# A mixture-of-experts kernel on one core: the plain float32 work of each turn of TensorE gathered into one run ahead of the down products

## The chip, the cores and the metric

The kernel runs on one core of one Trainium2 chip. The metric is the device time of one execution in microseconds, the median of the runs. Engine names are those of the profile: PE (TensorE), PEld (its weight loads), DVE (VectorE), ACT (ScalarE), POOL (GpSimd), SP (SyncE, which here only issues DMAs).

## The reference

8 x 1024 tokens of width 256 pass through a layer norm and a gated block, with a residual, and then through a second layer norm and a mixture of 8 experts of which each token uses 2, with a residual again. All in float32:

```python
# block 1, on the normalised x (D = 256, N = 16)
delta = softplus(x @ W1.T + b1)
Bm = x @ W2.T + b2
Cm = x @ W3.T + b3
dB = einsum('bld,bln->bldn', delta, Bm)
h = x[..., None] * dB
y = einsum('bln,bldn->bld', Cm, h)
# block 2, on the normalised result (E = 8, F = 512, TOP_K = 2)
probs = softmax(x @ router_kernel_DE)
weights, indices = top_k(probs, TOP_K)
norm_weights = softmax(weights)
act = silu(einsum('BSD,EDF->BSEF', x, kernel_gating_EDF))
up = einsum('BSD,EDF->BSEF', x, kernel_up_EDF)
down = einsum('BSEF,EFD->BSED', act * up, kernel_down_EFD)
out = einsum('BSED,BSE->BSD', down, full_weights_BSE)
```

## The kernel before, in words

The 8192 tokens are 64 columns of 128, taken in 32 **pairs** of columns. Block 1 and the routing of a pair go through stages: layer norm, transposes and products (`first_transposes`, `products`), softplus and gating, the second norm, transposes and router products (`second_transposes`, `logit`), the choice of two experts, and the places of the rows (`ranking`). Each row is then scattered into DRAM, sorted by expert. Block 2 runs over 135 **tiles** of 128 sorted rows of one expert (`TILES`): load the tile, transpose it (`transpose_x`), gate and up products (`gate_up`), silu, product (`fuse`), transpose h (`transpose_h`), down products (`down`), scale by the routing weight (`scale_y`), and add the rows to the output by an indirect DMA.

Two kinds of matmul matter. The expert weights and their inputs are split into a high and a low float32r part, and three products (high x high, high x low, low x high) replace one float32 product: `down` issues 12 matmuls of 256 columns, `gate_up` 12 of 512. The transposes, `products`, `logit` and both pair transposes are plain float32; in the trace each plain matmul that isn't a transpose has two entries, so the 4 products of a pair are 8. The bias of `products` is a float32r matmul of a row of ones (L1061).

The first 8 rounds (`fill`) do pairs only, while the weights come in. Then comes the main loop over **turns** t, one tile in each, and every four turns (i = 0 to 3) one pair advances through all its stages: in turn i = 0 PE does the pair's `products`, in i = 1 `ranking`, in i = 2 `second_transposes`, in i = 3 `logit` and `first_transposes`. The order of each engine's work is written out by hand (the functions `slot` of each engine, and the loop at the end of PE's). Engines run their lists in order and wait on semaphores. Turn t of PE before: `transpose_h(t-1)`, `down(t-2)`, `transpose_x(t+2)`, the pair's part, `gate_up(t+1)`. Turn t of ACT: `high_h(t-1)`, `scale_y(t-2)`, `high_x(t+2)`, the pair's part, `silu(t+1)`. The waits that the prediction speaks of:

- `high_h(k)` (L583) writes `ht`, of which there is one, so it waits until `down(k-1)` has read the one before (`down_done`); `low_h` on DVE (L883) follows it, and `transpose_h(k+1)` and `down(k)` wait for that.
- `scale_y(k)` (L591) reads the expert's number from a table into a register first (L586), and then waits for `down(k)`.
- In turns with i = 0, ACT's pair part is the softplus and the exponentials between two loads of its function table (L637, L656): Ln, Exp, `exp_logits`, `softplus_1` to `softplus_3` (L641 to L547). Only behind the second table load stands `silu(t+1)` (L578).
- `silu(k)` empties PSUM bank `gate`, of which there is one, and `gate_up(k+1)` waits for that (`act_done`, L1125) before its first matmul (L1128).
- SP loads tile t+3 in turn t, once POOL has kept the row numbers of the tile before (`ids_kept`, L421).

`products(s)` waits for `xt1_done`; its result is read by `softplus_1`. A pair has its `products` in the main loop from t = 0 (pair 6) to t = 100 (pair 31), in 26 turns.

Of the kernel before, what the change touches and what calls it, by code (L numbers as in the profile page):

```python
# [6 lines left out]
DC = D // P  # L7
TOKENS = 8 * 1024
COLS = TOKENS // P
G = 2  # L10
PAIRS = COLS // G
N = 16
NZ = D + 2 * N
# [12 lines left out]
TILES = TOP_K * TOKENS // P + E - 1  # L26
# [11 lines left out]
def moe_program(nc, x_in, wz_in, bz_in, router_in, gate_up_in, down_in, out):  # L38
# [13 lines left out]
    def place(name, shape, dt):  # L52
        size = 1
        for s in shape[1:]:
            size *= s
        size *= 2 if dt == bf16 else 4
        t = nc.alloc_sbuf_tensor_at(name, shape, dt, offset=at[0])
        at[0] += -(-size // 32) * 32
        return t
# [7 lines left out]
    start = at[0]  # L67
# [4 lines left out]
    start = at[0]  # L72
# [11 lines left out]
    wz = place("wz", [P, DC, NZ], f32)  # L84
    bz = place("bz", [P, NZ], f32r)
    ones_row = place("ones_row", [P, P], f32r)
# [4 lines left out]
    xt = place("xt", [P, G, DC, P], f32)  # L91
# [48 lines left out]
    with ctx:  # L140
# [3 lines left out]
        z = ctx.enter_context(nc.psum_tensor("z", [P, G, 512], f32))  # L144
# [105 lines left out]
        def need(eng, semaphore, value):  # L250
            if value > 0:
                eng.wait_ge(semaphore, value)
# [11 lines left out]
        def stages(s):  # L264

            return s + 2 in ALL_PAIRS, s + 1 in ALL_PAIRS, s in ALL_PAIRS, s - 1 in ALL_PAIRS, s - 2 in ALL_PAIRS
# [9 lines left out]
        def table_slot(k):  # L276

            return min(FROM + k // TURNS, SLOTS) - FROM + 1

        with nc.Block() as block:  # L280
# [199 lines left out]
            def _(eng):  # L480
# [10 lines left out]
                def flat(a):  # L491
                    return a.rearrange("p g n -> p (g n)")
# [77 lines left out]
                def high_x(k):  # L570
                    eng.wait_ge(tx_done, k + 1)
                    need(eng, up_done, k - 1)
                    A.activation(flat(xg_t[:, k % 2, 0]), xbank, ACT.Copy).then_inc(xh_done, 1)
# [6 lines left out]
                def high_h(k):  # L580
                    eng.wait_ge(th_done, k + 1)
                    need(eng, down_done, k)
                    A.activation(flat(ht[:, 0]), hbank, ACT.Copy).then_inc(hh_done, 1)  # L583

                def scale_y(k):
                    expert = eng.value_load(table[0:1, 0, k:k + 1], min_val=0, max_val=E - 1)  # L586
                    eng.wait_ge(down_done, k + 1)
                    eng.wait_ge(ids_kept, k + 1)
                    if k >= 2:
                        eng.wait_ge(*added_at(k - 2))  # L590
                    A.activation(yt[:, k % 2], ybank, ACT.Copy,  # L591
                                 scale=idw[:, k % 8, bass.ds(expert + 1, 1)].bitcast(f32)).then_inc(y_ready, 1)
# [33 lines left out]
                def slot(s, i, t):  # L626
                    measures, enters, first, second, third = stages(s)
                    if 1 <= t <= TILES:
                        high_h(t - 1)
                    if 2 <= t:  # L630
                        if t == 2 or (t - 2) % TURNS == 0:
                            eng.wait_ge(tabled, table_slot(t - 2))
                        scale_y(t - 2)
                    if t + 2 < TILES:
                        high_x(t + 2)
                    if i == 0 and (first or second or third):
                        A.preload_act_table_set("natural_log_exp_and_others")  # L637
                        if merged(s):
                            eng.wait_ge(stats1, s + 2)
                            eng.wait_ge(stats2, s)  # L640
                            own.mark(A.activation(ln[:], mv[:, :, :, 1], ACT.Ln, bias=EPS))  # L641
                            own.wait()
                            A.activation(y0[:], ln[:], ACT.Exp, scale=-0.5).then_inc(rs12, 1)
                        elif second:
                            eng.wait_ge(stats2, s)
                            rsqrt(1, rs2)
                        if third:
                            exp_logits(s)
                        if first:
                            made = softplus_1(s)  # L650
                            made = softplus_2(made)
                        if third:
                            exp_gap(s)
                        if first:
                            softplus_3(made)
                        A.preload_act_table_set("silu_and_others")  # L656
                    if i == 1 and second:
                        norm_x2(s)
                    if i == 2:
                        if enters:  # L660
                            norm_x(s)
                        if second:
                            copy_xt2(s)
                    if i == 3 and enters:
                        copy_xt1(s)
                    if t + 1 < TILES:
                        silu(t + 1)
# [381 lines left out]
            def _(eng):  # L1049
                T = nc.tensor  # L1050
# [4 lines left out]
                def products(s):  # L1055

                    eng.wait_ge(xt1_done, s + 1)
                    need(eng, z_free, s)
                    for c in range(G):
                        zc = z[:, c, 0:NZ]  # L1060
                        T.matmul(zc, ones_row[:], bz[:], start=True, stop=False, skip_group_check=True)  # L1061
                        for k in range(DC):
                            last = T.matmul(zc, xt[:, c, k], wz[:, k], start=False, stop=k == DC - 1,  # L1063
                                            skip_group_check=True)
                    last.then_inc(z_done, 1)

                def ranking(s):
# [30 lines left out]
                def first_transposes(s):  # L1098
                    eng.wait_ge(xn1, G * (s + 2))
                    if s < FROM:  # L1100
                        need(eng, xt1_done, s + 1)
                    else:
                        eng.wait_ge(xt2_done, s)
                    for c in range(G):
                        for k in range(DC):
                            last = T.transpose(x1_bank(s)[:, c, k], xn[:, c, k * P:(k + 1) * P], ident[:])
                    last.then_inc(t1_done, 1)
# [32 lines left out]
                def down(k, e):  # L1140
                    hi = down_hi[:, bass.ds(e, 1), :].rearrange("p a n -> p (a n)")
                    lo = dlo[:, k % 2]
                    eng.wait_ge(hl_done, k + 1)
                    need(eng, y_ready, k)
                    for c in range(FC):
                        w = slice(c * D, (c + 1) * D)
                        T.matmul(ybank, ht[:, 0, c], hi[:, w], start=c == 0, stop=False, skip_group_check=True)  # L1147
                        T.matmul(ybank, ht[:, 1, c], hi[:, w], start=False, stop=False, skip_group_check=True)  # L1148
                    eng.wait_ge(dlo_in[k % 2], 16 * (k // 2 + 1))
                    for c in range(FC):  # L1150
                        w = slice(c * D, (c + 1) * D)
                        last = T.matmul(ybank, ht[:, 0, c], lo[:, w], start=False, stop=c == FC - 1,  # L1152
                                        skip_group_check=True)
                    last.then_inc(down_done, 1)
# [13 lines left out]
                experts = {}  # L1168
# [10 lines left out]
                for t in range(TILES + 2):  # L1179
                    s, i = FROM + t // TURNS, t % TURNS  # L1180
                    measures, enters, first, second, third = stages(s)
                    if t + 1 < TILES:
                        experts[t + 1] = expert_of(t + 1)
                    if 1 <= t <= TILES:
                        transpose_h(t - 1)
                    if t >= 2:
                        down(t - 2, experts[t - 2])
                    if t + 2 < TILES:
                        transpose_x(t + 2)
                    if i == 0 and first:  # L1190
                        products(s)
                    if i == 1 and third:
                        ranking(s)
                    if i == 2 and second:
                        second_transposes(s)
                    if i == 3:
                        if second:
                            logit(s)
                        if enters:
                            first_transposes(s)  # L1200
                    if t + 1 < TILES:
                        gate_up(t + 1, experts[t + 1])

# [31 lines left out]
```

## Time and profile before

| | |
|---|---|
| time, median of 3 runs | 944.6 us (941.98 to 945.34) |
| the profiled execution: time, span | 941.52 us, 939.5 us |
| busy: PE, PEld | 822.6 us (88%), 718.1 us (76%) |
| busy: DVE, ACT, POOL | 524.4 us (56%), 531.9 us (57%), 410.9 us (44%) |
| mean granted TensorE clock | 0.943 |
| chain that ended last | PE 74%, ACT 7%, DMA 7%, issue 4%, DVE 4%, POOL 2% |

The span is the time from the first to the last instruction; the time of the execution holds 2 us more around it. Busy time is the sum of instructions' durations, overlaps counted once. Starts are recorded; the ends of matmuls are modelled, so the time that a matmul takes in a stream is read from one start to the next. The main loop runs from about 140 us to 925 us.

### The profile page before, as it was taken

Reading aid. Unit: us, or ns where it says so; the run is one execution under the profiler, and the core shown is the slowest. Engines: PE = TensorE matmul, PEld = TensorE weight load, DVE = VectorE, ACT = ScalarE, POOL = GpSimd, SP = SyncE. Lnnn points to the kernel's source line nnn. Section 1 sums busy time; section 2 is a strip of 40 time slices with the busy share of each in tenths; the row PEclk is TensorE's granted clock in tenths of the full one; section 3 lists DMA queues with packets and bytes.
Section 4 is the critical chain, followed back from the end, with each engine's and each line's share of the span. In section 5 each row is a group of like instructions: output and inputs, shape, how many; then the busy total and the mean of one; then the engine's idle time right before and its main releaser. Section 6 shows DMA issues by size and latency. Waiting matters only on the chain.

```text
span 939.5 us, 20314 instructions
## 1 busy us (share of the span) xinstructions
PE 822.6 (88%) x5010; PEld 718.1 (76%) x5010; DVE 524.4 (56%) x2113; ACT 531.9 (57%) x1086; POOL 410.9 (44%) x465
## 2 busy tenths in 40 slices
PE   0255529999999999999999999999999999799993
PEld 0133428888888888888888888888888888688882
DVE  0735535666666666666666666666666655333331
ACT  1564536666666666666666666666666654334431
POOL 3434532444444444444444444444444444433332
PEclk9865559999999999999999999999999999999997
DMA  9433433777777776767767676667767676666663
GB/s 373 165 123 102 149 112 100 181 181 181 182 178 179 182 182 182 179 177 179 182 181 182 180 181 178 177 176 178 178 175 178 162 183 174 164 176 161 164 159 67
DMA packets 78080, 160.70 MB, mean 171 GB/s; under 512 B 10258, under 2 KB 45076, under 8 KB 76820
## 3 DMA queue, kind: packets, MB, share of 16 engines
q1 hardware_dynamic: 51236, 115.94, 40.9%
q0 software_dynamic: 25584, 35.08, 20.9%
q10 hardware_dynamic: 1152, 8.39, 2.2%
q8 instruction: 49, 0.80, 0.3%
q14 instruction: 59, 0.48, 0.2%
HBM read 111.46 MB, written 49.00 MB: 171 GB/s over the span
## 4 chain that ended last, share of the span: by engine, by line
PE 74%; ACT 7%; DMA 7%; issue 4%; DVE 4%; POOL 2%; SPq 2%; ACTq 1%; POOLq 0%; DVEq 0%
PE gate L1128 7%; PE ybank L1152 6%; PE ybank L1148 6%; PE ybank L1147 6%; PE gate L1130 6%; PE gate L1129 6%; PE up L1130 6%; PE up L1128 6%; PE up L1129 6%; PE hbank L1137 6%; PE z L1063 5%; PE xbank L1113 3%; PE routing L1094 2%; DMA down_raw<-down_in 2%; POOL sorted_rows L442 2%
## 5 line engine op out<-in xcount | busy, mean ns | idle before, releaser
L429 POOL DMA_INDIRECT out<-yt,idw x135 | 212.9, 1577 | 400.0 <-ACT yt L591 275.3
L879 DVE TENSOR_TENSOR h<-h,up 128x512 f32<-128x512 f32 x135 | 92.9, 688 | 204.7 <-ACT h L578 199.9
L578 ACT ACTIVATE h<-gate 128x512 f32<-128x512 f32 x135 | 80.7, 598 | 190.2 <-PE hbank L1137 186.7
L442 POOL DMA_INDIRECT sorted_rows<-rows,pos x128 | 126.6, 989 | 53.4 <-issue 41.8
L1147 PE MATMUL ybank<-down_hi,ht 128*128 x540 | 145.3, 302 | 1.6 <-DVE ht L883 1.6
L1148 PE MATMUL ybank<-down_hi,ht 128*128 x540 | 134.0, 281 | 0.0
L583 ACT ACTIVATE ht<-hbank 128x512 fp32r<-128x512 f32 x135 | 80.6, 597 | 89.9 <-PE ybank L1152 89.9
L1128 PE MATMUL gate<-gate_up_hi,xg_t 128*128 x270 | 122.4, 453 | 8.0 <-ACT h L578 6.0
L883 DVE TENSOR_TENSOR ht<-hbank,ht 128x512 fp32r<-128x512 f32 x135 | 92.9, 688 | 38.4 <-ACT ht L583 36.8
L1130 PE MATMUL gate<-gate_up_hi,xg_t 128*128 x270 | 107.2, 397 | 0.0
L1129 PE MATMUL gate<-gate_up_lo,xg_t 128*128 x270 | 107.1, 397 | 0.0
L1128 PE MATMUL up<-gate_up_hi,xg_t 128*128 x270 | 106.5, 394 | 0.0
L1130 PE MATMUL up<-gate_up_hi,xg_t 128*128 x270 | 106.5, 394 | 0.0
L1129 PE MATMUL up<-gate_up_lo,xg_t 128*128 x270 | 105.8, 392 | 0.0
L1147 PEld LDWEIGHTS ybank<-down_hi,ht 128*128 128x128 f32 x540 | 102.0, 189 | 1.8 <-issue 1.8
L1148 PEld LDWEIGHTS ybank<-down_hi,ht 128*128 128x128 f32 x540 | 102.3, 189 | 0.0
L1152 PE MATMUL ybank<-dlo,ht 128*128 128x256 f32 x540 | 86.5, 283 | 0.0
L1063 PE MATMUL z<-wz,xt 128*128 128x288 f32 x256 | 82.9, 455 | 0.0
L1137 PE MATMUL hbank<-ident,h 128*128 128x128 f32 x540 | 80.9, 272 | 1.5 <-DVE ht L883 1.5
L1137 PEld LDWEIGHTS hbank<-ident,h 128*128 128x128 f32 x540 | 67.1, 140 | 19.2 <-DVE ht L883 1.7
L591 ACT ACTIVATE yt<-ybank,idw 128x256 f32<-128x256 f32 x135 | 64.0, 474 | 29.6 <-issue 18.6
L421 POOL COPY idw<-xg 128x9 int32<-128x9 int32 x135 | 70.1, 519 | 11.2 <-DMA xg<-sorted_rows 11.0
(130 smaller groups left out, 1575.9 us busy)
## 6 DMA issues: line engine op xcount, KB each, us to landing
dlo<-down_low SPq DMA_DIRECT2D x135, 512.0 KB, 4.0
xg<-sorted_rows SPq DMA_DIRECT2D x135, 132.5 KB, 2.6
gate_up_raw<-gate_up_in ACTq DMA_DIRECT2D x8, 1024.0 KB, 14.8
x<-x_in SPq DMA_DIRECT2D x32, 256.0 KB, 3.9
out<-x SPq DMA_DIRECT2D x32, 256.0 KB, 4.5
down_raw<-down_in SPq DMA_DIRECT2D x8, 512.0 KB, 4.6
down_low<-dlo SPq DMA_DIRECT2D x8, 512.0 KB, 2.9
out<-yt,idw POOLq DMA_INDIRECT x135, 4.0
```

The lines of the kernel that those rows point to most:

```text
L429: eng.indirect_dma_start(out, bass.IndirectOffsetOnAxis(idw[:, k % 8, 0:1].bitcast(u32), 0), yt[:, k % 2], None, compute_op=ALU.add).then_ ...
L442: eng.indirect_dma_start(sorted_rows, bass.IndirectOffsetOnAxis(pos[:, p % 2, k, c:c + 1], 0), rows[:, p % 2, c, :], None).then_inc(scatte ...
L879: V.tensor_tensor(h[:], h[:], up, ALU.mult).then_inc(h_done, 1)
L883: V.tensor_tensor(ht[:, 1].rearrange("p c n -> p (c n)"), hbank, ht[:, 0].rearrange("p c n -> p (c n)").bitcast(f32), ALU.subtract).then_i ...
L1063: last = T.matmul(zc, xt[:, c, k], wz[:, k], start=False, stop=k == DC - 1, skip_group_check=True)
L1128: T.matmul(bank, xg_t[:, k % 2, 0, c], hi[:, w], start=c == 0, stop=False)
L1129: T.matmul(bank, xg_t[:, k % 2, 0, c], lo[:, w], start=False, stop=False)
L1130: last = T.matmul(bank, xg_t[:, k % 2, 1, c], hi[:, w], start=False, stop=c == DC - 1)
L1137: last = T.transpose(hbank[:, c * P:(c + 1) * P], h[:, c * P:(c + 1) * P], ident[:])
L1147: T.matmul(ybank, ht[:, 0, c], hi[:, w], start=c == 0, stop=False, skip_group_check=True)
L1148: T.matmul(ybank, ht[:, 1, c], hi[:, w], start=False, stop=False, skip_group_check=True)
L1152: last = T.matmul(ybank, ht[:, 0, c], lo[:, w], start=False, stop=c == FC - 1, skip_group_check=True)
```

## The change

Three edits. In the loop of PE, `down(t-2)` moves from behind `transpose_h(t-1)` to behind the pair's part, so that a turn is `transpose_h(t-1)`, `transpose_x(t+2)`, the pair's part, `down(t-2)`, `gate_up(t+1)`. In `products` the two bias matmuls move behind the eight entries of the plain products. In ACT's `slot`, `high_x(t+2)` moves ahead of `scale_y(t-2)`. No instruction is added or removed, and no wait changes.

```diff
--- before.py
+++ after.py
@@ -627,12 +627,12 @@
                     measures, enters, first, second, third = stages(s)
                     if 1 <= t <= TILES:
                         high_h(t - 1)
+                    if t + 2 < TILES:
+                        high_x(t + 2)
                     if 2 <= t:
                         if t == 2 or (t - 2) % TURNS == 0:
                             eng.wait_ge(tabled, table_slot(t - 2))
                         scale_y(t - 2)
-                    if t + 2 < TILES:
-                        high_x(t + 2)
                     if i == 0 and (first or second or third):
                         A.preload_act_table_set("natural_log_exp_and_others")
                         if merged(s):
@@ -1057,11 +1057,12 @@
                     eng.wait_ge(xt1_done, s + 1)
                     need(eng, z_free, s)
                     for c in range(G):
-                        zc = z[:, c, 0:NZ]
-                        T.matmul(zc, ones_row[:], bz[:], start=True, stop=False, skip_group_check=True)
                         for k in range(DC):
-                            last = T.matmul(zc, xt[:, c, k], wz[:, k], start=False, stop=k == DC - 1,
-                                            skip_group_check=True)
+                            T.matmul(z[:, c, 0:NZ], xt[:, c, k], wz[:, k], start=k == 0, stop=False,
+                                     skip_group_check=True)
+                    for c in range(G):
+                        last = T.matmul(z[:, c, 0:NZ], ones_row[:], bz[:], start=False, stop=True,
+                                        skip_group_check=True)
                     last.then_inc(z_done, 1)
 
                 def ranking(s):
@@ -1183,8 +1184,6 @@
                         experts[t + 1] = expert_of(t + 1)
                     if 1 <= t <= TILES:
                         transpose_h(t - 1)
-                    if t >= 2:
-                        down(t - 2, experts[t - 2])
                     if t + 2 < TILES:
                         transpose_x(t + 2)
                     if i == 0 and first:
@@ -1198,6 +1197,8 @@
                             logit(s)
                         if enters:
                             first_transposes(s)
+                    if t >= 2:
+                        down(t - 2, experts[t - 2])
                     if t + 1 < TILES:
                         gate_up(t + 1, experts[t + 1])
 
```

PE, a turn with i = 0 of the main loop before, from the transposes of h to the first gate matmul (`hbank` is written by `transpose_h`, `ybank` by `down`, `xbank` by `transpose_x`, `z` by `products`, `gate` by `gate_up`):

```order
L1137 MATMUL hbank<-ident,h 128x128 x4
L1147 ISA
L1147 MATMUL ybank<-down_hi,ht 128x256
L1148 MATMUL ybank<-down_hi,ht 128x256
...
L1152 MATMUL ybank<-dlo,ht 128x256 x4
L1113 MATMUL xbank<-ident,xg 128x128 x2
L1061 MATMUL z<-bz,ones_row 128x288
L1063 MATMUL z<-wz,xt 128x288 x2
L1061 MATMUL z<-bz,ones_row 128x288
L1063 MATMUL z<-wz,xt 128x288 x2
L1128 ISA
L1128 MATMUL gate<-gate_up_hi,xg_t 128x512
```

The same turn now (its lines have new numbers: L1138 is the old L1137, L1114 the old L1113, and so on):

```order
L1138 MATMUL hbank<-ident,h 128x128 x4
L1114 MATMUL xbank<-ident,xg 128x128 x2
L1061 MATMUL z<-wz,xt 128x288 x4
L1064 MATMUL z<-bz,ones_row 128x288 x2
L1148 ISA
L1148 MATMUL ybank<-down_hi,ht 128x256
L1149 MATMUL ybank<-down_hi,ht 128x256
...
L1153 MATMUL ybank<-dlo,ht 128x256 x4
L1129 ISA
L1129 MATMUL gate<-gate_up_hi,xg_t 128x512
```

The transposes of x and the pair's products now stand ahead of `down`, and `gate_up` follows `down` directly.

ACT, the start of its turn with i = 0 before (L583 is `high_h`, L586 and L591 `scale_y`, L573 `high_x`):

```order
L583 ACTIVATE ht<-hbank 128x512
L586 TENSOR_LOAD table
L586 ISA x2
L591 ISA
L591 ACTIVATE yt<-ybank,idw 128x256
L573 ACTIVATE xg_t<-xbank 128x256
L637 ACT_TABLE_LOAD
```

The same turn now:

```order
L583 ACTIVATE ht<-hbank 128x512
L573 ACTIVATE xg_t<-xbank 128x256
L586 TENSOR_LOAD table
L586 ISA x2
L591 ISA
L591 ACTIVATE yt<-ybank,idw 128x256
L637 ACT_TABLE_LOAD
```

`high_x` now stands between `high_h` and the register load of `scale_y`; everything from the table load on stands where it stood.

## Rows read from the trace of the kernel before

**Rows 1.** Window of the pair turns: length; busy PE, PEld, DVE, ACT, POOL; granted clock; DMA.

```profile
167.50:762.00 594.50, 590.35 (x3749) 522.33 (x3747) 381.65 (x1618) 386.75 (x797) 279.01 (x326) 1.00 0.70 178
```

**Rows 2.** Waits in 170 to 760 us: in total, times, longest.

```profile
ACT h L578 <- PE hbank L1137: 119.3, 74, 2.8
...
PEld gate L1128 <- issue: 6.4, 25, 0.7
```

**Rows 3.** Timeline of PE, an i = 0 turn into the next: start, duration, instruction.

```profile
523.57 0.64 PE L1152 MATMUL ybank<-dlo,ht 128*128 128x256 f32 x4
524.05 0.38 PE L1113 MATMUL xbank<-ident,xg 128*128 128x128 f32 x2
...
524.40 1.13 PE L1063 MATMUL z<-wz,xt 128*128 128x288 f32 x4
...
525.51 1.13 PE L1063 MATMUL z<-wz,xt 128*128 128x288 f32 x4
526.26 0.61 PE L1128 MATMUL gate<-gate_up_hi,xg_t 128*128 x1
526.71 0.40 PE L1129 MATMUL gate<-gate_up_lo,xg_t 128*128 x1
...
529.23 0.60 PE L1137 MATMUL hbank<-ident,h 128*128 128x128 f32 x4
529.58 0.37 PE L1147 MATMUL ybank<-down_hi,ht 128*128 x1
529.78 0.29 PE L1148 MATMUL ybank<-down_hi,ht 128*128 x1
...
531.62 0.49 PE L1128 MATMUL gate<-gate_up_hi,xg_t 128*128 x1
```

**Rows 4.** Timeline of ACT, the same stretch.

```profile
524.31 0.60 ACT L583 ACTIVATE ht<-hbank 128x512 fp32r<-128x512 f32 x1 [0.83 <-PE ybank L1152]
525.05 0.47 ACT L591 ACTIVATE yt<-ybank,idw 128x256 f32<-128x256 f32 x1
525.42 0.37 ACT L573 ACTIVATE xg_t<-xbank 128x256 fp32r<-128x256 f32 x1
525.81 1.28 ACT L637 ACT_TABLE_LOAD   x1
...
530.78 0.60 ACT L578 ACTIVATE h<-gate 128x512 f32<-128x512 f32 x1
```

**Rows 5.** Timeline of ACT, another pair's turn i = 1.

```profile
697.66 0.60 ACT L578 ACTIVATE h<-gate 128x512 f32<-128x512 f32 x1
698.15 0.59 ACT L583 ACTIVATE ht<-hbank 128x512 fp32r<-128x512 f32 x1
698.63 0.48 ACT L591 ACTIVATE yt<-ybank,idw 128x256 f32<-128x256 f32 x1
```

**Rows 6.** Timeline of PE there.

```profile
698.50 0.49 PE L1128 MATMUL gate<-gate_up_hi,xg_t 128*128 x1 [0.66 <-ACT h L578]
```

**Rows 7.** Timeline of DVE, the stretch of rows 3.

```profile
527.66 0.17 DVE L756 TENSOR_TENSOR chosen<-picked 128x16 bf16<-128x16 f32 x1
```

**Rows 8.** Timeline of SP's DMA issues, turn i = 3: load of the tile transposed at 524.05.

```profile
519.49 0.33 SPq L313 DMA_DIRECT2D xg<-sorted_rows  x1
```

**Rows 9.** DMA issues by line: KB each, median us from issue to landing.

```profile
xg<-sorted_rows SPq DMA_DIRECT2D x135, 132.5 KB, 2.6
```

**Rows 10.** SP's issue of a load behind the last pairs.

```profile
810.46 0.35 SPq L313 DMA_DIRECT2D xg<-sorted_rows  x1
```

**Rows 11.** Timeline of PE: the wait for that load.

```profile
812.71 0.69 PE L1113 MATMUL xbank<-ident,xg 128*128 128x128 f32 x2 [2.58 <-DMA xg<-sorted_rows]
```

**Rows 12.** Timeline of PE, the pair turn without products.

```profile
768.74 0.49 PE L1128 MATMUL gate<-gate_up_hi,xg_t 128*128 x1 [1.54 <-ACT h L578]
```

**Rows 13.** Windows around two stops of PE (columns as in rows 1).

```profile
765.00:770.00 5.00, 3.46 (x29) 3.15 (x28) 2.31 (x11) 4.14 (x12) 1.80 (x2) 1.00 0.79 185
810.00:815.00 5.00, 2.42 (x9) 1.91 (x8) 1.23 (x3) 1.46 (x3) 2.24 (x3) 0.77 0.76 192
```

## The prediction

> **What bounds the kernel now.** I first read the windows: over the pair turns of the main loop PE is busy 590.35 of 594.50 us, at a granted clock of 1.00 (the 2.4 GHz level) [rows 1]. So either PE's stream gets shorter, or something new stops it. The waits of the same stretch hold one odd entry: 25 waits at the first gate load, put down to "issue", 6.4 us in all [rows 2]. There are 25 such turns with a pair's products and a `down` in front (t = 4 to 100), so I followed one of them through the timelines of PE and ACT. The boundary at which `down` gives way to the next work is 524.05 [rows 3]. ACT's `high_h`, which waits for that `down`, starts 0.26 us later, at 524.31. Behind it come `scale_y`, `high_x`, the table load, the softplus, the second table load, and at 530.78 `silu`: 6.47 us after `high_h` [rows 4]. PE's first gate product of the next turn starts at 531.62 [rows 3], 0.84 us after that `silu`. In another pair, where ACT was late and PE's wait is put down to `silu` openly, it is again 0.84 us: 697.66 to 698.50 [rows 5, 6]. So the "issue" waits are `silu` too: from `down`'s boundary a chain on ACT of 0.26 + 6.47 + 0.84 = 7.57 us ends at the gate products of the following turn, and PE's own work in between is as long but for those 6.4 / 25 = 0.26 us. **PE and this chain are in balance once in every pair.** The reader is to see that balance: it doesn't show in any share of busy time.
>
> **The change, part by part.**
>
> *What PE saves by fewer changes between plain and float32r work: 0.* The first float32r product after plain ones looks dear: 0.61 us for the first gate product after the pair's products against 0.40 of the next, 0.37 for the first of `down` against 0.29 [rows 3]. By durations, one such change less in each of 135 turns would save 0.08 x 135 = 11 us. By starts it costs nothing: from the first of four transposes to the second product of `down` pass 529.23 to 529.78 = 0.55 us. A transpose costs 0.11 (four last 0.60, two 0.38, so 0.22 for two), a product of `down` 0.12 (four from 523.57 to 524.05): 4 x 0.11 + 0.12 = 0.56. Nothing is left over for the change of kind; the long first product is one whose start is drawn early, while the one before still streams. The Trainium skill, Perfetto Trace Analysis, section "Tensor Engine Instruction (MATMUL, LD_WEIGHTS)", says that the profiler estimates a matmul's end and that its start is the start of its operand reads. By that section the 11 us are not there; the trace's starts agree (0.55 us against 0.56). I take 0 and keep 11 us of gain for the range.
>
> *The bias products at the end of `products`: 0.* The same ten entries, still in front of the same reader. From 525.51 to 526.71 four plain entries and one gate product take 1.20 us, of which the gate product 0.23 (its twelve run from 526.71 to 529.23 with eleven pitches) [rows 3]; four plain entries take 0.97, whatever stands around them.
>
> *`down` behind the transposes of x and the pair's work.* In turns i = 0 it is passed by two transposes and ten entries of products: from 524.05 to 526.71 less one gate pitch of 0.23 = **2.43 us** [rows 3]. PE's total is unchanged, but the chain on ACT starts at the end of `down`, so it starts 2.43 us later, while the work that covered it shrinks by the same 2.43: to 7.57 - 2.43 = 5.14 us (`gate_up`, transposes, ranking, `down`). The chain needs 7.57. PE is in order, so behind the gate product that waits nothing can pass, and the next turns hang on it. From one such gate product to the next, PE's work to the next `down` plus the chain make the period; the first grows by 2.43 us and the chain is as it was.
>
> *`high_x` ahead of `scale_y`.* Before, `scale_y` starts 0.74 us after `high_h` [rows 4]; where `high_h` had nothing to wait for and the register load ran ahead, it is 0.48 [rows 5]. With `high_x` (0.37 to 0.39 from start to start) in between, the register load can run beside it. The chain up to the table load is then 0.48 + 0.37 + 0.39 = 1.24 us instead of 525.81 - 524.31 = 1.50: **0.26 us back**. The bounds: nothing, if the load only starts when `high_x` ends, and 0.37, if all of `high_x` hides beside the load.
>
> *Sum for a pair:* 2.43 - 0.26 = 2.17 us. In the first pair turn (t = 0) no `down` stands in front; in the two last (t = 104 and 108) there are no products, and `down` is passed by two transposes alone (0.22 us), against 0.26 gained: nothing. So 25 x 2.17 = **54.3 us**.
>
> *The other turns.* In i = 1, `ranking` (L1073) now stands ahead of `down` and waits for `chosen`, which starts 527.66 - 524.05 = 3.61 us after the boundary [rows 7], less the 0.26; PE gets there 3.4 us after it. That is a wait of some 0.3 us, inside the 2.2 us in which PE would wait for `silu` anyway: 0. In i = 2 `down`, and with it ACT's turn, starts six transposes (0.66 us) later, in i = 3 six transposes and eight entries of `logit` (an estimate of 1.5 us at 0.11 each). ACT has room there: in 74 turns its `silu` had to wait for the gate products, up to 2.8 us [rows 2], and only the turns i = 0 lack that wait. So 0. The tightest is SP: a tile's load goes out at 519.49, behind POOL's work that hangs on `scale_y` of turn i = 2, and is wanted at 524.05 [rows 3, 8]. Now it goes out about 0.75 us later (the 0.66 of turn i = 2, and `scale_y` 0.1 behind its old place) and is wanted 1.43 us earlier (`down` is no longer in front): 524.05 - 1.43 - 519.49 - 0.75 = 2.38 us are left. A load takes 2.6 us by the median [rows 9], and the one that PE openly waited for was in use 2.25 us after its issue, 810.46 to 812.71 [rows 10, 11]: 0 to 0.3 us in 25 pairs. I take 0 and keep 8 us for the range.
>
> *Behind the pairs.* A wait for a tile (2.58 us) [rows 11] now holds up the `down` behind it: 12 x 0.12 = 1.4 us, once. In the turns after it PE's list is as long as before.
>
> *Before the loop* only the bias products move, where PE waits for other engines most of the time: 0.
>
> Together 54.3 + 1.4 = 55.7 us. The profiled execution took 941.5 us, so it would take 997.2; the median of the runs lies 3.1 us above that execution: 944.6 + 55.7 = **1000.3 us**, and I say 1000.
>
> **The rivals.**
>
> *The order of PE does pay, and the chain gives way* (the other side: faster). Place: the first float32r product of each run. Price: 0.08 us in 135 turns, and for the two bias products that no longer alternate in 32 pairs up to 2 x 0.21 us (the 0.61 against 0.40) each, together 11 + 13 = 24 us, so 921 us. It decides only if ACT's chain can be 2.4 us shorter than it was, else the stop of PE eats any gain. Against it: the starts, and the 0.84 us that are the same in both pairs. Chance 0.03.
>
> *Nothing happens.* If the 0.84 us were PE's own issue time and not `silu`, the chain would have slack, and the time would be 944 to 946 us. Against it: PE's wait was 0.26 us on average [rows 2] and 0.66 in the late pair [rows 6], yet the gate keeps the same distance to `silu` in both [rows 3 to 6]. Chance 0.04.
>
> *The clock falls with each stop.* PE's stop of some 2 us comes once in 26 us. After a stop of 2.58 us the granted clock was 0.77 over 5 us, after one of 1.54 us it stayed at 1.00 [rows 11 to 13]; the new stop lies between. If it fell as in that window, 0.23 x 5 = 1.2 us, and about as much in the next one, would go in each pair: 25 x 2.3 = 58 us more, 1058 us. Chance 0.06.
>
> *A second chain joins* (the tile load in i = 0, or the copies of ACT in i = 2 ahead of `logit`): up to 0.7 us in a pair, 1005 to 1018 us. Chance 0.08.
>
> **How the numbers follow.** My forecast has 0.79. Its own range: 1000 less 11 for the changes of kind and less 4 for a better gain on ACT gives 985; plus 6.5 if ACT gains nothing and 8 for the tile load gives 1014. That range also takes in half of the fourth rival, so it leaves out less than 2 in 10, and I give it as it is. A measurement of this kernel can tell about 0.5% (5 us) from no change. Slower by more than that: 0.79 + 0.06 + 0.08 = 0.93. Within 0.5%: 0.04. Faster: 0.03.
>
> **What would show it.** In the profile after, the gate product (L1129 there) of each turn i = 1 should wait for ACT's `silu` openly, some 2.0 us in 25 pairs, and still start 0.84 us after it; the table loads (L637) should lie about 25.9 us apart instead of 23.7; `scale_y` should start 0.8 to 0.9 us after `high_h`, and the table load 1.24; PE's busy time should hardly change; the clock should stay at 1.00. I am wrong if that gate product starts on time, if PE's starts get closer at the changes of kind, or if the period grows with no wait for `silu`.

## The result

The changed kernel takes 1031.95 us (median of 4 runs, 1030.34 to 1033.23) against 944.63 us before: a ratio of 1.0932, with a 95% interval of 1.0909 to 1.0954. It is slower, as forecast, but by 87 us and not by 56; the range ended at 1014. The profiled execution took 1032.7 us, with a span of 1030.9. (In the sessions of the experiments the kernel before measured 941.8 and 941.3 us; each ratio below is against the runs of its own session, and against these the changed kernel's 1032 us would be 90 us more.)

The page of the profile after, busy time by engine and the granted clock in 40 slices:

```profile
PE 865.0 (84%) x5010; PEld 738.5 (72%) x5010; DVE 522.5 (51%) x2113; ACT 524.2 (51%) x1086; POOL 411.4 (40%) x465
...
PEclk9865579999999999999999999999999999999998
```

PE has the same 5010 matmuls and is busy for 42 us longer: the matmuls themselves got slower somewhere. The slices don't show it, because a 9 stands for everything from 0.90 up. The waits of the kernel after between 170 and 850 us (in total, times, longest):

```profile
ACT h L578 <- PE hbank L1138: 117.0, 73, 3.3
...
PEld gate L1129 <- issue: 50.7, 25, 2.0
PE gate L1129 <- ACT h L578: 45.7, 25, 1.8
...
PEld routing L1071 <- DVE chosen L756: 7.9, 24, 0.6
...
PEld xbank L1114 <- DMA xg<-sorted_rows: 5.3, 15, 0.9
```

The two `gate` rows are one stop, seen by the weight load and by the matmul. It stands openly under `silu` now: 25 times, 1.8 us each, where [rows 2] had 25 waits of 0.26 us. Ranking waits 0.33 us in 24 pairs, the tile loads 5.3 us in 15 turns. ACT's timeline in one turn i = 0 and the next (start, duration, instruction):

```profile
524.94 0.60 ACT L583 ACTIVATE ht<-hbank 128x512 fp32r<-128x512 f32 x1 [3.48 <-PE ybank L1153]
525.43 0.38 ACT L573 ACTIVATE xg_t<-xbank 128x256 fp32r<-128x256 f32 x1
525.77 0.47 ACT L591 ACTIVATE yt<-ybank,idw 128x256 f32<-128x256 f32 x1
526.26 1.28 ACT L637 ACT_TABLE_LOAD   x1
...
531.23 0.60 ACT L578 ACTIVATE h<-gate 128x512 f32<-128x512 f32 x1
```

From `high_h` to the table load 1.32 us (1.50 before), to `silu` 6.29 (6.47) [rows 4]. PE's timeline through the same stop and up to the next pair's `down`:

```profile
529.60 0.64 PE L1153 MATMUL ybank<-dlo,ht 128*128 128x256 f32 x4
532.07 0.49 PE L1129 MATMUL gate<-gate_up_hi,xg_t 128*128 x1 [1.84 <-ACT h L578]
532.40 0.39 PE L1130 MATMUL gate<-gate_up_lo,xg_t 128*128 x1
532.63 0.53 PE L1131 MATMUL gate<-gate_up_hi,xg_t 128*128 x1
532.96 0.63 PE L1129 MATMUL gate<-gate_up_hi,xg_t 128*128 x1
533.38 0.63 PE L1130 MATMUL gate<-gate_up_lo,xg_t 128*128 x1
...
535.94 0.50 PE L1130 MATMUL up<-gate_up_lo,xg_t 128*128 x1
536.28 0.40 PE L1131 MATMUL up<-gate_up_hi,xg_t 128*128 x1
...
548.34 0.44 PE L1114 MATMUL xbank<-ident,xg 128*128 128x128 f32 x2
548.61 2.11 PE L1061 MATMUL z<-wz,xt 128*128 128x288 f32 x8
550.34 0.64 PE L1064 MATMUL z<-bz,ones_row 128*128 128x288 f32 x2
550.82 0.28 PE L1148 MATMUL ybank<-down_hi,ht 128*128 x1
...
552.25 0.40 PE L1129 MATMUL gate<-gate_up_hi,xg_t 128*128 x1
```

The gate product starts 0.84 us after `silu`, as in [rows 3 to 6]. What is new stands behind it: the products of `gate_up` come 0.23 us apart at first (532.40 to 532.63), then 0.42 (532.96 to 533.38), and closer again at the end of the turn (0.34, 535.94 to 536.28). That is the clock. Two windows of 5 us, each from the end of such a stop (length; busy PE, PEld, DVE, ACT, POOL; granted clock; DMA):

```profile
424.00:429.00 5.00, 5.00 (x32) 4.44 (x33) 3.06 (x10) 2.38 (x6) 1.90 (x3) 1.00 0.47 111
450.00:455.00 5.00, 4.97 (x17) 3.98 (x18) 2.28 (x6) 1.88 (x5) 1.91 (x3) 0.66 0.43 102
```

In the first the clock stays at 1.00 (2.4 GHz) and 32 matmuls run; in the second it is at 1.2 GHz for most of the time and 17 run. Over the 25 pairs, 18 windows show 0.66 and 7 show 1.00. In the kernel before all 25 show 1.00. So the time went in two ways: into the stops, and into the slow products behind 18 of them. From gate product to gate product a pair takes 26.1 us on average where the clock held (26.0 to 26.2, one 26.7) and 27.7 where it fell (27.5 to 28.2); before it took 23.8.

### The profile page after: what moved, and what is told of

It reads as the page before. It is cut to its first block, busy times and chain, and to the rows that moved or that the text cites. A ratio compares the mean times of both kernels' runs of the same rounds, so it can differ in the third digit from the quotient of the medians.

```text
span 1030.9 us, 20314 instructions
## 1 busy us (share of the span) xinstructions
PE 865.0 (84%) x5010; PEld 738.5 (72%) x5010; DVE 522.5 (51%) x2113; ACT 524.2 (51%) x1086; POOL 411.4 (40%) x465
## 4 chain that ended last, share of the span: by engine, by line
PE 56%; ACT 13%; issue 9%; DMA 9%; POOL 4%; DVE 3%; ACTq 3%; SPq 2%; POOLq 0%; DVEq 0%
PE z L1061 6%; PE gate L1129 5%; PE ybank L1153 4%; PE ybank L1148 4%; PE gate L1131 4%; PE ybank L1149 4%; PE gate L1130 4%; PE up L1129 4%; PE up L1130 4%; PE up L1131 4%; PE hbank L1138 4%; ACT L637 3%; DMA xg<-sorted_rows 3%; POOL sorted_rows L442 3%; ACTq L586 3%
## 5 line engine op out<-in xcount | busy, mean ns | idle before, releaser
L583 ACT ACTIVATE ht<-hbank 128x512 fp32r<-128x512 f32 x135 | 80.6, 597 | 231.0 <-PE ybank L1153 230.9
L1130 PE MATMUL gate<-gate_up_lo,xg_t 128*128 x270 | 112.9, 418 | 0.0
L1129 PE MATMUL up<-gate_up_hi,xg_t 128*128 x270 | 112.3, 416 | 0.0
L1130 PE MATMUL up<-gate_up_lo,xg_t 128*128 x270 | 111.2, 412 | 0.0
L1131 PE MATMUL up<-gate_up_hi,xg_t 128*128 x270 | 110.0, 407 | 0.0
L1129 PEld LDWEIGHTS gate<-gate_up_hi,xg_t 128*128 128x128 f32 x270 | 53.2, 197 | 60.6 <-issue 53.7
L1061 PE MATMUL z<-wz,xt 128*128 128x288 f32 x256 | 79.6, 461 | 4.1 <-ACT xt L568 4.1
L1138 PE MATMUL hbank<-ident,h 128*128 128x128 f32 x540 | 81.3, 273 | 1.5 <-DVE ht L883 1.5
L1138 PEld LDWEIGHTS hbank<-ident,h 128*128 128x128 f32 x540 | 67.8, 141 | 19.9 <-DVE ht L883 1.7
```

What stands on the lines that cost most here:

```text
L1061: T.matmul(z[:, c, 0:NZ], xt[:, c, k], wz[:, k], start=k == 0, stop=False, skip_group_check=True)
L1129: T.matmul(bank, xg_t[:, k % 2, 0, c], hi[:, w], start=c == 0, stop=False)
L1130: T.matmul(bank, xg_t[:, k % 2, 0, c], lo[:, w], start=False, stop=False)
L1131: last = T.matmul(bank, xg_t[:, k % 2, 1, c], hi[:, w], start=False, stop=c == DC - 1)
L1138: last = T.transpose(hbank[:, c * P:(c + 1) * P], h[:, c * P:(c + 1) * P], ident[:])
```

## The experiments

Two theories. **The chain and the clock:** `down` behind the pair's products starts ACT's chain later, PE stops for as long as that chain outlasts PE's own work, and the stop then lets the clock fall. **Costs of the order itself:** the other turns, the bias products, the tile loads or ACT's swap carry part of the 87 us. Each experiment changes one of these.

### One turn in four put back

The changed kernel with `down` in front again in turns i = 0 alone:

```diff
+                    if t >= 2 and i == 0:
+                        down(t - 2, experts[t - 2])
                     if t + 2 < TILES:
                         transpose_x(t + 2)
...
-                    if t >= 2:
+                    if t >= 2 and i != 0:
                         down(t - 2, experts[t - 2])
```

> The changed kernel, but in the turns with a pair's products (i = 0) down goes first again; in the other three turns it stays behind the plain float32 work. If the whole loss comes from ACT's chain that starts at the end of down in turns i = 0, the stop of PE ahead of the gate products of turn i = 1 shrinks from 1.9 us to under 0.3, the clock stays at 1.00, and the time is 938 to 948 us. If moving down behind the plain work costs something in any turn (tile loads, ranking, the copies ahead of logit), at least a quarter of the 87 us stays: 960 us or more.

Measured: 940.58 us, ratio 0.9990 (0.9972 to 1.0008): no difference from the kernel before can be measured. The waits of this kernel from 170 to 760 us:

```profile
PEld gate L1129 <- issue: 0.5, 2, 0.4
```

So the whole loss goes with the turns i = 0, and of these 25 have a pair's products with a `down` in front. And in three turns of four PE changes between plain and float32r work once less than before, which gains nothing that can be measured, though PE hardly waits here (0.5 us at the gate loads).

### The other way round

The changed kernel with `down` behind the plain work in turns i = 0 alone (the conditions of the last diff exchanged):

```diff
+                    if t >= 2 and i != 0:
+                        down(t - 2, experts[t - 2])
                     if t + 2 < TILES:
                         transpose_x(t + 2)
...
-                    if t >= 2:
+                    if t >= 2 and i == 0:
                         down(t - 2, experts[t - 2])
```

> The changed kernel, but down stays behind the plain work only in turns i = 0; in the other three it goes first again, as before. If turns i = 0 carry the whole loss, the time is the changed kernel's: 1024 to 1036 us, a stop of 1.9 us in 25 pairs and the clock falling in 15 to 20 of them. If the other turns add waits (tile loads behind a later scale_y, ranking ahead of down), it is lower by as much.

Measured: 1031.19 us, ratio 1.0947 (1.0911 to 1.0982), the time of the changed kernel. PE's timeline in one of the stops, and the window of 170 to 830 us (columns as above):

```profile
530.26 0.65 PE L1153 MATMUL ybank<-dlo,ht 128*128 128x256 f32 x4
...
533.52 0.79 PE L1129 MATMUL gate<-gate_up_hi,xg_t 128*128 x1 [2.31 <-ACT h L578]
```

```profile
170.00:830.00 660.00, 604.16 (x3614) 529.47 (x3613) 363.42 (x1556) 368.42 (x768) 268.94 (x312) 0.94 0.60 155
```

The stop is 2.31 us here and not 1.9 (`ranking` stands behind `down` again, so its wait for `chosen` no longer takes a piece of it), and the clock fell in 23 of the 25 pairs, more than the 15 to 20 that I had written. A pair whose clock held takes 25.95 us here against 26.1 in the changed kernel, and the clock falls five times more; the times agree.

### The three edits apart

`down` on PE alone, the rest as before:

```diff
-                    if t >= 2:
-                        down(t - 2, experts[t - 2])
                     if t + 2 < TILES:
                         transpose_x(t + 2)
...
+                    if t >= 2:
+                        down(t - 2, experts[t - 2])
                     if t + 1 < TILES:
                         gate_up(t + 1, experts[t + 1])
```

> The kernel before with the move of down on PE alone; the bias products and ACT's order are as before. If the move of down carries the loss and the swap on ACT gave back 0.19 us in a pair, the time is the changed kernel's plus about 5 us: 1034 to 1045 us (a stop of 2.1 us instead of 1.9, and the clock falling in as many pairs or more). If the swap or the bias products carry part of the loss, it is under 1030 us.

Measured: 1030.34 us, ratio 1.0955 (1.0926 to 1.0985). That is 4 us below the range that I wrote, though the chain is as long as before (6.47 to 6.48 us in most pairs of its trace). The stop is not longer, as I had written, but 1.84 us again: `ranking`, ahead of it, waits 0.52 us for `chosen` instead of 0.33 and takes up the 0.19. And the clock fell in 15 pairs instead of 18: three falls of 1.6 us are about what a chain longer by 0.19 us costs in 25 pairs. How often it falls is not a fixed number for a stop of this length, and I had taken it for one.

ACT's swap alone, in the kernel before:

```diff
+                    if t + 2 < TILES:
+                        high_x(t + 2)
                     if 2 <= t:
...
                         scale_y(t - 2)
-                    if t + 2 < TILES:
-                        high_x(t + 2)
```

> The kernel before with high_x ahead of scale_y on ACT and nothing else. If the chain of 7.57 us on ACT is what the gate product of turn i = 1 waits for in the kernel before too, it ends 0.19 us earlier or more (the table load 1.32 us behind high_h instead of 1.50 to 2.10), PE's 25 waits of 6.4 us in all go, and the time falls by 3 to 7 us: 938 to 942. If PE's own stream is the bound there, nothing moves: 944 to 945.

Measured: 940.28 us, ratio 0.9982 (0.9970 to 0.9994): a gain of 1.7 us, just clear of no change by its interval, where I wrote 3 to 7. The waits from 170 to 760 us:

```profile
PEld gate L1128 <- issue: 2.9, 9, 0.5
...
PE gate L1128 <- ACT h L578: 1.6, 5, 0.4
```

The chain did get shorter, and in most pairs PE no longer waits for it: 9 waits are left of 25. But PE's own stream comes right behind. From the last product of `ranking` to the gate product pass 0.12 us now and 0.23 before in most pairs, and 25 x 0.11 = 2.8 us is all that there was to have. Of all the kernels here this and the first experiment's are the fastest, and they differ by nothing that was measured.

The bias products alone, in the kernel before:

```diff
                     for c in range(G):
-                        zc = z[:, c, 0:NZ]
-                        T.matmul(zc, ones_row[:], bz[:], start=True, stop=False, skip_group_check=True)
                         for k in range(DC):
-                            last = T.matmul(zc, xt[:, c, k], wz[:, k], start=False, stop=k == DC - 1,
-                                            skip_group_check=True)
+                            T.matmul(z[:, c, 0:NZ], xt[:, c, k], wz[:, k], start=k == 0, stop=False,
+                                     skip_group_check=True)
+                    for c in range(G):
+                        last = T.matmul(z[:, c, 0:NZ], ones_row[:], bz[:], start=False, stop=True,
+                                        skip_group_check=True)
```

> The kernel before with the two bias products of each pair behind the eight plain entries and nothing else. By the distances between PE's starts a change between plain and float32r work costs nothing, so the time is that of the kernel before within 2 us. By the durations (0.61 against 0.40 us for the first product after plain ones) it saves 0.2 to 0.4 us in each of 26 pairs, 5 to 11 us.

Measured: 940.84 us, ratio 1.0001 (0.9983 to 1.0019). The time alone can't decide, which I had overlooked: the gate product of the next turn waits for the chain that starts at `down`, not at the products, so a saving here could go into that wait. PE's starts decide:

```profile
524.07 0.38 PE L1114 MATMUL xbank<-ident,xg 128*128 128x128 f32 x2
...
526.50 0.39 PE L1129 MATMUL gate<-gate_up_hi,xg_t 128*128 x1
526.73 0.39 PE L1130 MATMUL gate<-gate_up_lo,xg_t 128*128 x1
```

The first gate product lasts 0.39 us now and no longer 0.61 [rows 3], but from the first transpose to the second gate product pass 2.66 us (524.07 to 526.73), as before (524.05 to 526.71). Nor do the changes left out in the first experiment show: where PE hardly waits, a pair takes 23.56 us there and 23.60 with ACT's swap alone (medians). No cost of these changes can be measured.

### A tenth of the dose

`down` behind the two transposes of x but ahead of the pair's work, all else as before:

```diff
-                    if t >= 2:
-                        down(t - 2, experts[t - 2])
                     if t + 2 < TILES:
                         transpose_x(t + 2)
+                    if t >= 2:
+                        down(t - 2, experts[t - 2])
```

> The kernel before with down behind the two transposes of x, but ahead of the pair's work, in all turns: a tenth of the dose. If ACT's chain from the end of down sets the start of the next gate products, each of 25 pairs grows by the 0.22 us of the two transposes, and PE's stop (0.15 + 0.22 us) is too short for the clock to fall: plus 5 to 7 us, 946 to 950. If the loss of the changed kernel has to do with the pair's products as such, or only begins at a longer stop, the time stays at 941 to 944.

Measured: 951.42 us, ratio 1.0108 (1.0076 to 1.0139): plus 10 us where 5 to 7 were expected. The waits from 170 to 760 us:

```profile
PEld gate L1128 <- issue: 13.0, 25, 1.0
...
PE gate L1128 <- ACT h L578: 10.8, 25, 0.9
```

All 25 pairs wait, 13.0 us in all against 6.4 [rows 2]: 0.26 us more in a pair, where the theory has 0.22. The two transposes are there (from a gate product to the next boundary of `down` pass 16.33 us, and 16.11 before), and the chain is 0.06 us longer on average (7.74 against 7.68), as in more pairs `scale_y` comes late behind `high_h` and the register load that stands between them. The clock held everywhere. Of the 9.5 us between the two profiled spans 6.3 lie between the first and the last of these gate products, 1.9 ahead of the first and 1.1 in the two pair turns behind the last; these last two I have not explained.

### The stop filled

The changed kernel, with small matmuls put into `down` of the turns i = 1, so that PE works in part of the time in which it stood. They go to an unused half of `down`'s bank. With 16 of them:

```diff
-                def down(k, e):
+                def down(k, e, fillers=0):
...
+                    for _ in range(fillers):
+                        T.matmul(ybank2[:, D:D + P], ones[:], ones[:], start=True, stop=True, skip_group_check=True)
                     eng.wait_ge(dlo_in[k % 2], 16 * (k // 2 + 1))
...
-                        down(t - 2, experts[t - 2])
+                        down(t - 2, experts[t - 2], 16 if i == 1 and t >= 5 and s in ALL_PAIRS else 0)
```

> The changed kernel with 16 bf16 matmuls of 128 columns, whose results nobody reads, inside down of each turn i = 1 that has the stop, so that PE works through most of the 1.9 us in which it stood. It adds work to PE and takes no wait away. If the stop costs twice, by its length and by a clock that falls to half after it, the clock stays at 1.00, the gate product starts where it did, and the time falls by 25 to 33 us, to 998 to 1007 us. If the clock isn't part of the loss, or falls for another reason, the time stays at 1030 us or grows.

(In this form the results of `down` in those turns come out changed; the number and form of its matmuls are not. The form below leaves the results as they are.) Measured: 1002.89 us, ratio 1.0645 (1.0620 to 1.0669). More work on PE made the kernel 29 us faster than the changed kernel's 1031.95 (26 us, if each is measured against the kernel before of its own session). PE's timeline in one stop, and the window of 170 to 830 us:

```profile
541.57 1.07 PE L1151 MATMUL ybank<-ones 128*128 128x128 bf16 x16
542.45 0.72 PE L1155 MATMUL ybank<-dlo,ht 128*128 128x256 f32 x4
544.15 0.49 PE L1129 MATMUL gate<-gate_up_hi,xg_t 128*128 x1 [0.98 <-ACT h L578]
```

```profile
170.00:830.00 660.00, 631.20 (x4178) 548.94 (x4177) 385.33 (x1635) 386.15 (x809) 282.07 (x327) 1.00 0.63 163
```

With 6 of them, without a start flag (in the diff, `start=False, stop=False` in the matmul and 6 in place of 16):

> The changed kernel with 6 bf16 fillers instead of 16 in down of the turns i = 1 (without a start flag, so that they leave the sums of down alone). They take 0.06 us each, so PE still stands for about 1.5 us where it stood 1.84 us and, with 16 fillers, 0.98. If the length of the stop decides how often the clock falls, it falls in fewer than 18 pairs, and the time is 1003 us plus 1.6 us for each pair in which it falls: 1003 to 1025. If any stop over about 1 us lets it fall as often, the time is 1028 to 1033.

Measured: 1001.66 us, ratio 1.0658 (1.0599 to 1.0717), the same as with 16. One stop, and the window:

```profile
541.91 0.51 PE L1151 MATMUL ybank<-ones 128*128 128x128 bf16 x6
542.23 0.72 PE L1155 MATMUL ybank<-dlo,ht 128*128 128x256 f32 x4
544.24 0.49 PE L1129 MATMUL gate<-gate_up_hi,xg_t 128*128 x1 [1.28 <-ACT h L578]
```

```profile
170.00:830.00 660.00, 619.51 (x3944) 537.38 (x3943) 386.38 (x1638) 386.96 (x811) 282.73 (x329) 1.00 0.64 163
```

The clock is at 1.00 through all pairs in both. Six fillers of 0.05 us each (541.91 to 542.23) are enough: the stop is 1.28 us here and about 1.4 in most pairs, and the 30 us (27 by the sessions) are back. A pair takes 26.1 us, as in the changed kernel where its clock held. The gate products still wait for `silu`; only the clock is cured.

## Why the prediction was right in its sign and wrong in its size

- **The balance and the chain: right.** The gate product follows `silu` by 0.84 us in the kernel after too, the stop stands in exactly the 25 pairs named, and one turn in four carries all of it (940.58 us with that turn put back, 1031.19 with it alone).
- **2.43 us for the work that `down` is moved behind: right.** From the gate product to the next boundary of `down`, a pair whose clock held takes 18.6 to 18.8 us (one 19.3), and 16.1 before: 2.5 to 2.7, with some waits for tiles in it.
- **0.26 us back from ACT's swap: mis-sized, and made up for.** It is 6.47 - 6.29 = 0.18 us in the pairs without a late `scale_y`. Over all 25 pairs the chain is 0.28 us shorter (7.68 to 7.40 on average), as the late ones are nearly gone too; but with `down` alone they are nearly gone as well (7.60), so that part isn't the swap's. In all, a pair whose clock held takes 26.14 - 23.80 = 2.34 us more instead of 2.17: 4 us over the 25.
- **Tile loads and ranking: nearly right.** PE waits 5.3 us for tile loads in 15 turns, part of the 4 us just named; I took 0 and kept 8 for the range. Ranking's 0.33 us lies inside the time in which PE would wait for `silu`, as said.
- **Behind the pairs: near in size, the reason not shown.** The rest from the last pair turn's gate product on takes 151.2 us, against 148.7: 2.5 where I had 1.4. But it takes 151.7 with ACT's swap alone, where `down` goes first, and 149.2 with the 6 fillers, where `down` goes behind; so this difference can't be put down to the move. The waits for tiles there, which [rows 11] answer to, are these:

```profile
894.39 0.44 PE L1114 MATMUL xbank<-ident,xg 128*128 128x128 f32 x2 [1.54 <-DMA xg<-sorted_rows]
...
902.04 0.44 PE L1114 MATMUL xbank<-ident,xg 128*128 128x128 f32 x2 [2.53 <-DMA xg<-sorted_rows]
...
911.00 0.44 PE L1114 MATMUL xbank<-ident,xg 128*128 128x128 f32 x2 [3.78 <-DMA xg<-sorted_rows]
```

- **The changes between plain and float32r work at 0: right.** By durations the bias products alone would have saved 5 to 11 us; by PE's starts they take the same 2.66 us in both orders. The Trainium skill, Perfetto Trace Analysis, section "Tensor Engine Instruction (MATMUL, LD_WEIGHTS)", says that a matmul's end in the profile is estimated; the starts of this case agree, since the long first product costs nothing there.
- **The clock: the step that failed.** The fall was a rival with a chance of 0.06, on the ground that the new stop lies between one of 1.54 us that the clock outlasted and one of 2.58 that it did not [rows 11 to 13]. Two single stops can't bound that, and the term counts 25 times, so that a fall in a part of the pairs is already a large cost. It fell in 18 pairs, where the forecast itself had the clock stay at 1.00 and PE's busy time hardly change (it grew by 42 us). My price was too high as well: 2.3 us a fall, against 27.7 - 26.1 = 1.6 measured. 18 x 1.6 = 29 us; the filled stops took back 29 and 30 us, or 26 and 27 measured against the kernel before of their own session. So this one term is most of the distance between the forecast and the result: without it the kernel takes 1002 to 1007 us, where 1000 was forecast, and the 4 us of the pairs are in what is left.

## What to carry to other kernels

Before moving work ahead of an instruction, ask which other engine starts a chain at its end: the move delays that chain by the whole of the work, and takes the same work away from its cover. An engine can be busy for 99% of a stretch and still be in balance with such a chain; a gap that is always the same after one instruction of another engine (here 0.84 us behind `silu`) gives it away, whatever name the profile puts to the wait. And a new stop on PE has two prices, its length and the clock behind it; where the first can't be avoided, a few filler matmuls may save the second.

## What the runs showed of the hardware

How often the clock fell, by the length of PE's stop in 25 pairs of each kernel (the wait before the gate product, and the number of 5 us windows behind it with a granted clock under 0.95):

| kernel | stop, us | pairs in which it fell |
|---|---|---|
| 16 fillers | 0.9 to 1.0 | 0 |
| 6 fillers | 1.3 to 1.5 | 0 |
| the changed kernel | 1.84 (one 1.69) | 18 |
| `down` alone | 1.84 (one 1.75) | 15 |
| `down` late in turns i = 0 alone | 2.31 (one 2.58) | 23 |

PE works for some 24 us between two such stops. Of the stops up to 1.5 us none let the clock fall, of those of 1.84 us most did, and stops of the same length went both ways. In the changed kernel all 18 falls come after PE is at work again: the clock is at 1.00 through the whole stop, the products behind it start 0.23 us apart and only then 0.42. With the stop of 2.31 us the clock had fallen before the gate product in 11 of the 23 pairs, as in this one, whose gate product starts at 588.46 (window within the stop):

```profile
588.15:588.45 0.30, 0.00 (x0) 0.00 (x0) 0.20 (x1) 0.30 (x2) 0.00 (x0) 0.50 0.85 287
```

There the falls follow an order: from one pair to the next the fall begins earlier against the gate product (0.77, 0.15, -0.03, -0.20 us and on), until it is late again (0.87, behind a pair that was spared). So which stops cost is not simply chance; what sets the order, and why one stop of 1.84 us goes free and another doesn't, no run here shows. I had expected neither the short distance from harmless to costly nor that 0.3 us of filler work would undo it.
